# ScalarE turns the image, q and two of the four products of a four-way scan, so that the other engines read contiguous rows

**Trace summary.** How to read it: one execution, slowest core, us unless ns; L and a number is a source line. 1 busy time by engine, 2 the same in 40 slices (tenths; PEclk the granted TensorE clock), 3 DMA queues, 4 the chain that set the end, 5 groups by cost and what they waited for, 6 DMA issues and landing times.

```text
span 329.0 us, 3592 instructions
## 1 busy us (share of the span) xinstructions
PE 283.8 (86%) x1055; PEld 123.0 (37%) x1055; DVE 246.5 (75%) x506; ACT 152.9 (46%) x302; POOL 16.1 (5%) x18
## 2 busy tenths in 40 slices
PE   4899998996599999898899997979997878892686
PEld 3534433241243235346323254533233336221553
DVE  7544899943666999699999988999999767306371
ACT  2638916315465511486733028765401156761142
POOL 7000300000200000002000000200000000000000
PEclk9999999999969999899999979999999599998569
DMA  6100000000000000000000000000000000000000
GB/s 193 25 0 3 0 0 0 1 0 0 1 0 2 0 2 1 0 2 1 33 0 0 0 0 0 0 14 18 0 2 1 0 2 0 32 0 0 2 0 33
DMA packets 4343, 3.02 MB, mean 9 GB/s; under 512 B 2276, under 2 KB 3432, under 8 KB 4328
## 3 DMA queue, kind: packets, MB, share of 16 engines
q1 hardware_dynamic: 4328, 2.84, 2.8%
HBM read 1.79 MB, written 1.05 MB: 9 GB/s over the span
## 4 chain that ended last, share of the span: by engine, by line
PE 49%; DVE 31%; issue 10%; ACT 8%; DVEq 1%; POOL 0%; POOLq 0%; ACTq 0%
PE pC L556 7%; PE pB L629 6%; PE pA L509 6%; PE pC L695 5%; PE pD L509 3%; PE pB L509 3%; PE pD L730 3%; PE pC L564 3%; DVE ln_p L1075 2%; PE pD L685 2%; PE pC L720 2%; PE pD L686 2%; DVE ln_mv L1079 1%; DVE hs L998 1%; DVE hs L1007 1%
## 5 line engine op out<-in xcount | busy, mean ns | idle before, releaser
L402 ACT ACTIVATE probs<-pD 128x512 f32<-128x512 f32 x64 | 37.6, 594 | 32.1 <-PE pD L686 31.8
L629 PE MATMUL pB<-hs,center 128*128 128x512 f32 x64 | 42.7, 818 | 0.0
L695 PE MATMUL pC<-probs,v 128*64 128x512 f32 x128 | 34.5, 616 | 1.4 <-ACT probs L402 1.0
L685 PE MATMUL pD<-keys_hl 128*128 128x512 f16 x64 | 24.8, 388 | 2.8 <-DVE keys_hl L1100 2.4
L686 PE MATMUL pD<-keys_lh,keys_hl 128*128 128x512 f16 x64 | 24.5, 382 | 0.0
L1152 DVE TENSOR_TENSOR xpad<-xpad,gate 128x512 f32<-128x512 f32 x32 | 20.1, 686 | 3.7 <-PE pD L730 3.5
L556 PE MATMUL pC<-xpad,wconv_pair 128*128 128x512 f32 x48 | 21.9, 605 | 0.1
L629 PEld LDWEIGHTS pB<-hs,center 128*128 128x128 f32 x64 | 12.1, 196 | 24.8 <-issue 22.2
L730 PE MATMUL pD<-ident,xpad 128*128 128x128 f32 x128 | 19.1, 297 | 2.4 <-issue 2.1
L730 PEld LDWEIGHTS pD<-ident,xpad 128*128 128x128 f32 x128 | 15.3, 152 | 13.0 <-issue 12.2
L425 ACT ACTIVATE probs<-pD 128x512 f32<-128x512 f32 x32 | 17.5, 593 | 5.0 <-PE pD L730 5.0
(11 more groups left out here) (204 smaller groups left out, 510.7 us busy)
## 6 DMA issues: line engine op xcount, KB each, us to landing
x_tok<-in_x_dram SPq DMA_DIRECT2D x4, 256.0 KB, 3.2
out_dram<-x SPq DMA_DIRECT2D x3, 256.0 KB, 2.0
out_dram<-x SPq DMA_DIRECT2D x2, 128.0 KB, 1.9
cw_pair<-in_L_conv_conv_w_dram SPq DMA_DIRECT2D x2, 96.0 KB
cw_last<-in_L_conv_conv_w_dram SPq DMA_DIRECT2D x1, 192.0 KB
w_in<-in_L_conv_w_in_dram SPq DMA_DIRECT2D x2, 64.0 KB
expert<-in_L_ffn_expert_w_dram SPq DMA_DIRECT2D x2, 64.0 KB
bias_blk<-in_L_ffn_expert_b_dram SPq DMA_DIRECT2D x8, 2.0 KB
```

Source lines behind the costliest of these rows:

```text
L402: act.activation(probs[:, m, half(hh)], pD[:, half(u % 2)], ACT.Exp, scale=KEY_SCALE ** -2, accum_out=o_s[:, m, hh:hh + 1]).then_inc(s["pr ...
L629: last = pe.matmul(pB[:, half(hh)], center[:], views[k][:, hh * H // 2:(hh + 1) * H // 2, :], start=first, stop=False)
L685: pe.matmul(bank, own, keys_hl[:, half(hh)], start=True, stop=False)
L695: last = pe.matmul(pC[hh * C:hh * C + C, 0:HALF], v1[:, m, 0:C], probs[:, m, half(hh)], start=m == 0, stop=m == J - 1)
```

**Starting point.**

| what | value |
|---|---|
| median of 3 runs | 329.68 us (329.49 to 329.87) |
| time of the profiled execution, its span | 330.7 us, 329.0 us |
| TensorE busy | 283.8 us (86%) |
| VectorE busy | 246.5 us (75%) |
| ScalarE busy | 152.9 us (46%) |
| mean granted TensorE clock | 0.938 of full speed |
| chain of waits that ended last | TensorE 49%, VectorE 31%, issue 10%, ScalarE 8% |

**Reference program.**

```python
xs = jnp.stack([x_flat, x_t, jnp.flip(x_flat, 1), jnp.flip(x_t, 1)], axis=1)   # x_t: H and W exchanged
...
ys = _selective_scan(xs, dts4, A, Bp4, Cp4, D_param, b_dt)
y = ys[:, 0] + transpose(ys[:, 1]) + flip(ys[:, 2]) + transpose(flip(ys[:, 3]))
y = (y - mu) * rsqrt(var + LN_EPS) * ln_w + ln_b
y = y * silu(z)
return y @ w_out
...
t = t + attention(layernorm(t)); t = t + moe(layernorm(t))
```

**Modification.** ScalarE makes a turned copy of the image (xaT), of q (in q2) and of the products of directions 1 and 3 (g1 in the tile of db, g3 in that of bu1). VectorE's products bu1, bu3 and the sum of q read the copies, and so do directions 1 and 3 on TensorE. Each reader waits for the copy. The two buffers of convolution weights move into the tile of hs1, which makes room for xaT. The branch that runs only when the higher states are alive keeps the old order of reading.

```diff
+            def turn_image(b):
+                act.activation(tr(xaT[:]), im(of(xa, b)), ACT.Copy).then_inc(s["x_turned"], 1)
+
+            def turn_q(b):
+                act.wait_ge(s["q_ready"], b + 1)
+                act.activation(tr(q2[:]), im(q[:]), ACT.Copy).then_inc(s["q_turned"], 1)
+
+            def turn_product(b, k):
+                act.wait_ge(s["g_ready"], 4 * b + k + 1)
+                act.activation(tr((g1 if k == 1 else g3)[:]), im(hs[k][:]), ACT.Copy).then_inc(s["g_turned"], 1)
...
             decays(0)
+            turn_image(0)
             front(1)
             front(2)
+            turn_q(0)
+            turn_product(0, 1)
             act.preload_act_table_set(EXP_LN)
             softplus_args(1)
             softplus_exp(1)
             softplus_log(1)
+            turn_product(0, 3)
             live_decays(0)
+            turn_image(1)
             inner_squares(0)
...
                 weights(b, 4, UNITS)
+                turn_q(b + 1)
                 attended(b)
+                turn_product(b + 1, 1)
+                turn_product(b + 1, 3)
                 live_decays(b + 1)
                 layer_norm(2 * b + 1)
                 router_inputs(b)
                 if more:
+                    turn_image(b + 2)
                     softplus_args(b + 2)
...
-            def direction(k, first):
-                views = (im(hs[0][:]), tr(hs[1][:]), im(hs[2][:])[:, ::-1, ::-1], tr(hs[3][:])[:, ::-1, ::-1])
+            image_order = (im(hs[0][:]), im(g1[:]), im(hs[2][:])[:, ::-1, ::-1], im(g3[:])[:, ::-1, ::-1])
+            scan_order = (im(hs[0][:]), tr(hs[1][:]), im(hs[2][:])[:, ::-1, ::-1], tr(hs[3][:])[:, ::-1, ::-1])
+
+            def direction(k, first, views):
...
-                    pe.wait_ge(s["g_ready"], 4 * b + k + 1)
-                    last = direction(k, k == 0)
+                    if k % 2 == 0:
+                        pe.wait_ge(s["g_ready"], 4 * b + k + 1)
+                    else:
+                        pe.wait_ge(s["g_turned"], 2 * b + k // 2 + 1)
+                    last = direction(k, k == 0, image_order)
...
-                dve.tensor_tensor(im(bu[1][:]), im(db[:]), tr(xab), ALU.mult).then_inc(s["scan_vec"], 1)
+                dve.wait_ge(s["x_turned"], b + 1)
+                dve.tensor_tensor(bu[1][:], db[:], xaT[:], ALU.mult).then_inc(s["scan_vec"], 1)
                 dve.tensor_tensor(bu[2][:, ::-1], db[:, ::-1], xab, ALU.mult).then_inc(s["scan_vec"], 1)
-                dve.tensor_tensor(back(bu[3]), back(db), tr(xab), ALU.mult).then_inc(s["scan_vec"], 1)
+                dve.tensor_tensor(bu[3][:, ::-1], db[:, ::-1], xaT[:], ALU.mult).then_inc(s["scan_vec"], 1)
...
-                on("scan_vec", base + 13)(dve.tensor_tensor(im(q2[:]), im(q[:]), tr(q[:]), ALU.add))
+                dve.wait_ge(s["q_turned"], b + 1)
+                on("scan_vec", base + 13)(dve.tensor_tensor(q2[:], q[:], q2[:], ALU.add))
```

More of the change, by code:

```diff
@@ L51, in hybrid_block @@
         w_in2 = sb("w_in2", [P, 2 * DI])
-        cw_pair = sb("cw_pair", [P, 3, DI])
-        cw_last = sb("cw_last", [P, 3, DI])
         wxp = sb("wxp", [DI, DTR + 2 * NS])
@@ L111, in hybrid_block @@
         hs = [big(f"hs{k}") for k in range(4)]
+        cw_pair, cw_last = (hs[1][:, i * 3 * DI:(i + 1) * 3 * DI].rearrange("p (a d) -> p a d", a=3) for i in range(2))
         bcp_t = big("bcp_t")
@@ L118, in hybrid_block @@
         pT = sb("pT", [P, HALF])
+        xaT = big("xaT")
+        g1, g3 = db, bu[1]
         marg = sb("marg", [DI, 1])
@@ L177, in hybrid_block @@
             moe_made half_done x_done stored
-            live_w live_bc live_decay live_vec live_clear live_sum norm_vec""".split()
+            x_turned q_turned g_turned live_w live_bc live_decay live_vec live_clear live_sum norm_vec""".split()
         s = {n: sem(n) for n in names}
@@ L224, in _ @@
                              conv_w[:, part, 0, :].partition_broadcast(C)).then_inc(s["w_loaded"], 16)
-            sp.dma_start(cw_last[:], conv_w[:, 2, 0, :].partition_broadcast(P)).then_inc(s["w_loaded"], 16)
+            sp.dma_start(cw_last, conv_w[:, 2, 0, :].partition_broadcast(P)).then_inc(s["w_loaded"], 16)
             sp.dma_start(wxp[:], w_xproj).then_inc(s["w_loaded"], 16)
@@ L620, in live_rows @@
                     for k in range(4):
-                        direction(k, False)
+                        direction(k, False, scan_order)
                     pe.sem_inc(s["pe_seen"], 1)
@@ L932, in _ @@
             dve.tensor_scalar(a_clip[:], alog[:], LOG_MAX, None, ALU.min).then_inc(s["a_clipped"], 1)
-            dve.tensor_tensor(wconv_pair[:], cw_pair[:],
+            dve.tensor_tensor(wconv_pair[:], cw_pair,
                               w_in2[:, 0:DI].unsqueeze(1).to_broadcast([P, 3, DI]), ALU.mult).then_inc(s["weights"], 1)
-            dve.tensor_tensor(wconv_last[:], cw_last[:],
+            dve.tensor_tensor(wconv_last[:], cw_last,
                               w_in2[:, 0:DI].unsqueeze(1).to_broadcast([P, 3, DI]), ALU.mult).then_inc(s["weights"], 1)
```

**Effect.** Run time went down by 0.86%.

| what | before | after |
|---|---|---|
| median time | 329.75 us (329.49 to 329.87, 4 runs) | 327.14 us (326.84 to 327.84, 4 runs) |
| span of the profiled execution | 329.0 us | 326.1 us |
| TensorE busy | 283.8 us (86%) | 273.9 us (84%) |
| VectorE busy | 246.5 us (75%) | 238.8 us (73%) |
| ScalarE busy | 152.9 us (46%) | 182.9 us (56%) |

The ratio of after to before is 0.9914, with a 95% interval of 0.9888 to 0.9941: faster by 2.6 us (0.9%), about a third of the 7.3 us that were forecast. The time lies at the slow end of the range of 317.5 to 328.0 us. Each ratio in this document leaves out executions that ran over 1.5% above the fastest of their kernel, so it can differ a little from the quotient of the medians beside it.

A forecast was written before the change was run, and what follows sets the result against it. The prediction took TensorE's passes to bound image 0 and the first step, VectorE the two later steps. Gains of 1.8 + 2.0 + 1.4 + 1.4 + 0.7 = 7.3 us gave 322.4 us, range 317.5 to 328.0 us.

The forecast's parts named there:

- the price of a ScalarE copy: Five added ScalarE copies per image, estimated at 1.1 us each from an exponential of the same size, most of it hidden.
- image 0 gains 1.8 us: Image 0: TensorE's shorter passes save 3.4 us, but direction 3 waits for a copy behind a softplus, so 1.8 us count.
- strongest way to a slower kernel: Each step: 2.2 us copies delay oT and direction 3, TensorE's clock falls; ends near 332 us; slower overall given 0.10.
- the first step gains 2.0 us: First step: TensorE's passes set the router's transposes; once shortened, VectorE's norm, 1.4 us earlier, becomes the limit; about 2.0 us.
- the second step gains 1.4 us: First of the two later steps: set by VectorE, whose shorter bu1 and bu3 gain 1.4 us.
- the third step: Second of the two later steps: also set by VectorE, gaining 1.4 us from bu1 and bu3.
- the end gains 0.7 us: After the last step's products: VectorE's shorter sum of q gains a further 0.7 us.

**Why the forecast had the direction right and the size wrong.**

The forecast was 322.4 us, a gain of 7.3 us; the measured gain was 2.6 us. The main cause of the difference is image 0, the part of the kernel from the delta rows of image 1 to the convolution of image 3, ahead of the steps: forecast as a gain of 1.8 us, it lost 2.4 us, a difference of 4.2 us. Three turned copies on ScalarE, each 0.9 us longer than forecast, stand ahead of TensorE's last pass there, and TensorE, idle until then, comes back at the lower clock.

**Wrong: the price of a ScalarE copy.** It was put at 1.1 us, from an exponential over 128x1024 elements that reads and writes in order. Measured, a turned copy of the same size takes 2.0 us. The profile held the warning: VectorE's products with a turned operand took 1.93 us against 1.21 us, and TensorE's turned passes twice the contiguous ones. Moving the turn to a third engine does not take the cost away. It stays at 2.0 us when the copy reads turned and writes in order; that kernel took 327.55 us against 330.58 us, like the change itself. The number of copies was off the other way: five per image were named, and there are four. ScalarE's busy time grew by 30.0 us, where five copies of 1.1 us in each of four images would make 22 us.

**Wrong: image 0 gains 1.8 us** of the 3.4 us that TensorE's shorter passes save there. The step was right that the last of the four passes, over the product of direction 3, waits for a copy behind the softplus of image 1. But there are three copies in that queue, of q and of two products, and with 0.9 us more each the pass starts at 65.90 us in the trace. TensorE stands idle for 3.65 us ahead of it and is at the lower of its two levels when it comes back: eight matmuls take 2.92 + 2.48 us. With the two product copies of image 0 taken out, and all others kept, this part takes 14.01 us (14.00 before the change), against 16.43 us with them, and the kernel took 324.88 us against 330.58 us (ratio 0.9835, 0.9751 to 0.9920). With eight idle-filling matmuls added instead, it takes 14.8 us: 1.6 us of the 2.4 us are the clock, and 0.8 us is what the waits cost beyond the 3.4 us that TensorE's shorter passes save. As an estimate from these traces, copies of 1.1 us would bring the last pass 2.7 us (3 x 0.9) forward; with the 1.6 us of the clock taken off too, image 0 would take 12.1 us, a gain of 1.9 us, close to the forecast 1.8. So the path was right; the price of the copy, and the clock behind the wait, which the sum put at nothing, were wrong. The forecast's strongest way to a slower kernel named both, the copy at 2 us and the lower clock after a wait, but took them for unlikely and placed them in the steps; they came in image 0.

**Right in mechanism: the first step gains 2.0 us.** VectorE's norm is the new limit, as forecast: the router's transposes now wait for it. With the product copies of image 0 out, that stage took 57.68 us against 59.71 us at an equal mean clock of 0.94, which is the 2.0 us. The change itself shows 3.16 and 2.66 us less in its two traces, at mean clocks of 0.97 and 0.94. The clock may be the difference between these two; why even the second gains 0.6 us more than forecast was not isolated.

**Right in mechanism: the second step gains 1.4 us.** It took 59.5 us against 61.3 us, 1.8 us less, at a mean clock of 0.97 in both. Part of that may be where the low clock fell: four matmuls of the delta rows took 3.18 us instead of 3.65, but the direct rows behind them 2.42 us instead of 1.88. The next matmuls, which wait for ScalarE, then started 0.4 us sooner after the router's transposes than before. Here VectorE's shorter products count only because TensorE's passes are short as well: with the image and q turned but the products left as before, the passes ended last again, and a step gained 0.4 to 0.5 us. The forecast credited these stages to VectorE alone; it missed that TensorE's passes lay only 0.2 us behind. What the shorter passes would give alone was not run.

**Missed: the third step.** The same 1.4 us were forecast, 0.23 us came. From the router's transposes to ScalarE's square of the centred sum (L382) it took 10.21 us (187.34 to 197.55) against 8.98 us before: the router's small matmuls took 2.64 us against 1.95 us, and the direct rows 2.76 us against 1.89 us, at the lower clock (mean of the step 0.94, against 0.97 before). A second execution of the change repeats it (61.07 us for the step). Without the product copies of image 0 the same step takes 58.16 us at the full clock, but the end is 2.9 us longer; with copies that read turned, and all of them in place, it takes 58.17 us and the end 80.56 us. Where the low clock falls thus changes with small differences in what came before; what places it stays open.

**Right: the end gains 0.7 us** by q's shorter sum, which went from 1.87 to 1.14 us on the chain of work that ended last; the stage took 0.76 and 0.85 us less in the two pairs of traces.

Sum by stage, from one trace of each kernel: +0.75 at the start (which a second trace of the kernel before shows too, so it is not the change), +2.43, -3.16, -1.84, -0.23, -0.85, together -2.90 us.

**What to carry to other kernels.**

A turned operand cost each of the three engines extra time here, so a turned copy on a less busy engine pays only where it is off the path; price it from a row that has the same strides, not from one of the same size. Before adding work to an engine that is only half busy over the span, list what it does in order in each stage: at 46% busy, ScalarE had a stage where three copies and a softplus stood in one queue ahead of the reader (busy for 12.7 us of a stage of 16.4 us). Where a change leaves TensorE idle, charge the wait and the slower matmuls behind it. To price one stage, compare kernels whose other stages agree: the one without the product copies of image 0 and the one whose copies read turned differ by 2.5 us in span, and by 2.6 us in image 0.

**What the runs showed of the hardware.**

- A ScalarE copy of 128x1024 float32 from SBUF to SBUF takes 2.0 us with a step of 32 elements on the target, and 2.0 us with it on the source; in order, an activation of that size from SBUF takes 1.05 to 1.15 us.
- After 3.65 us of idleness TensorE ran eight matmuls in 5.40 us (65.90 to 71.30), partly at the lower of its two clock levels; with the stretch filled by matmuls of no use, in 3.70 us (64.64 to 68.34), at the higher one. Work that computes nothing shortened that stage by 1.6 us. The Trainium skill's page "TensorE: Matmul & The Clock Gate", in "HAM oscillation", tells of a kernel whose waits between groups of matmuls make TensorE start the next group at the lower clock; these two traces agree.
- The lower clock of the later stages falls at the same place in two executions of one kernel and elsewhere in a kernel that differs only slightly ahead of them: the third step and the end took 61.07 + 77.61 us in the change and 58.16 + 80.52 us without the product copies of image 0, the same sum of 138.68 us, but the second step took 59.51 us in the one and 58.20 us in the other.
